# A fused cross-attention and mixture-of-experts kernel: three small pieces of work moved to other engines

## What was changed

Three parts. (1) The last feed-forward tile's hidden product is no longer split first and turned by a DMA: TensorE turns the float32 product into PSUM, and ScalarE and VectorE split it from there. (2) The second normalisation of token tiles 0 to 11 moves from VectorE to ScalarE, for which GpSimd computes a negated mean times the reciprocal root. (3) The output bias is no longer added by GpSimd to each tile of x: one product with a piece of the identity adds it to the first 77 rows of B (head 0's keys, whose probabilities sum to one), so its load comes earlier. In the scatter, the wait for the scaled tile moves behind the waits for earlier scatters.

```diff
@@ -272,7 +273,8 @@
         xn2t_mm, xn2t_ok, gate_mm, lg_ok = (sem(n) for n in ("xn2t_mm", "xn2t_ok", "gate_mm", "lg_ok"))
-        rt = sem("rt")
+        rt, nm_ok, pow_ok = sem("rt"), sem("nm_ok"), sem("pow_ok")
+        N2_ACT = NT - 4
         cut_ok, max8_ok = sem("cut_ok"), sem("max8_ok")
@@ -401,6 +405,7 @@
             load_x_all(1)
+            sp.dma_start(bo_b[:], bo.partition_broadcast(P)).then_inc(bo_in, 16)
             for g in range(2):
@@ -418,7 +423,6 @@
                 sp.dma_start(xn2_rows[rows, :], zero).then_inc(zero_out, 16)
-            sp.dma_start(bo_b[:], bo.partition_broadcast(P)).then_inc(bc_in, 16)
             sp.dma_start(gb_b[:], gbias.partition_broadcast(P)).then_inc(bc_in, 16)
@@ -469,6 +473,8 @@
+                if t == T_END:
+                    return
                 at_least(sp, w2_mm, t - 1)
@@ -551,18 +557,27 @@
                 even, odd = b_terms(2 * g, 0), b_terms(2 * g + 1, 1)
+                if g == 0:
+                    pe.wait_ge(bo_in, 16)
                 rest = b_terms(2 * g, 1)
...
                     end = i == len(even) - 1
-                    mm = b_product(*even[i], start=(i == 0), stop=(end and not rest))
+                    more = rest or g == 0
+                    mm = b_product(*even[i], start=(i == 0), stop=(end and not more))
                     if end:
-                        mm.then_inc(half_mm if rest else b_mm, 1)
+                        mm.then_inc(half_mm if more else b_mm, 1)
                     mm = b_product(*odd[i], start=(i == 0), stop=end)
...
                         mm.then_inc(b_mm, 1)
+                    if g == 0 and end:
+                        pe.wait_ge(half_mm, 1)
+                        for b in range(B):
+                            mm = pe.matmul(b_bank(0)[0:J, b], con[:, C_ID:C_ID + J], bo_b[:], start=False, stop=(b == B - 1),
+                                           skip_group_check=True)
+                        mm.then_inc(b_mm, 1)
                 if rest:
-                    pe.wait_ge(half_mm, 1)
+                    pe.wait_ge(half_mm, 2)
                     for i in range(len(rest)):
@@ -726,6 +741,16 @@
                 mm.then_inc(x0_mm, 1)
+
+            def end_turn():
+
+                pe.wait_ge(h_ok, 2 * NF)
+                for g, blocks in enumerate((range(4), range(4, HC))):
+                    for c in blocks:
+                        w = min(P, HID - c * P)
+                        mm = pe.transpose(ps[0:w, END_BANKS[g], (c % 4) * P:(c % 4 + 1) * P],
+                                          sg[:, T_END % 2, c * P:c * P + w], con[:, C_ID:C_ID + P])
+                    mm.then_inc(end_mm, 1)
@@ -798,13 +823,19 @@
                 at_least(pe, y_ok, t - 1)
-                pe.wait_ge(ht_in[t % 2], (t // 2) * 16 + 16)
+                if t == T_END:
+                    pe.wait_ge(endh_ok, 3)
+                    pe.wait_ge(endl_ok, 2)
+                else:
+                    pe.wait_ge(ht_in[t % 2], (t // 2) * 16 + 16)
                 for c in range(HC):
                     terms = ((c, 0), (HC + c, 0), (c, 1)) if c < HC - 1 else ((c, 0), (c, 1))
+                    if t == T_END and c == HC - 1:
+                        terms = ((c, 0), (None, 0), (c, 1))
                     for n, (block, pl) in enumerate(terms):
-                        mm = pe.matmul(ps[:, Y_BANKS[t % 2], 0:D], ht[:, t % 2, block, :],
-                                       weights(wbase + (pl * WC + W13C + c * D), D),
-                                       start=(c == 0 and n == 0), stop=(c == HC - 1 and n == 1))
+                        lhs = end_lo if block is None else ht[:, t % 2, block, :]
+                        mm = pe.matmul(ps[:, Y_BANKS[t % 2], 0:D], lhs, weights(wbase + (pl * WC + W13C + c * D), D),
+                                       start=(c == 0 and n == 0), stop=(c == HC - 1 and n == len(terms) - 1))
                 mm.then_inc(w2_mm, 1)
@@ -834,6 +865,8 @@
                     down(s - 2, eids.pop(s - 2) * (2 * WC))
+                if s == T_END:
+                    end_turn()
@@ -883,6 +916,13 @@
                 act.activation(x_h[:, i % 2], ps[:, 7, 0:D].rearrange("p (k t) -> p k t", k=KD), ACT.Copy).then_inc(xh_ok, 1)
+
+            def normalise2(i):
+                act.wait_ge(rstd_ok, i + 1)
+                stored(act, i - 2)
+                at_least(act, xn2t_mm, i - 1)
+                act.activation(xn2b[:, i % 2], x1b[:, i % 2], ACT.Identity, bias=nmr2[:, i % 2:i % 2 + 1],
+                               scale=rstd2[:, i % 2]).then_inc(xn2_ok, 1)
@@ -930,6 +970,8 @@
                     x_high(n + 1)
+                if on(n, LAG_XN2):
+                    normalise2(n - LAG_XN2)
                 if n == W_STEP:
@@ -1004,12 +1046,27 @@
+            def end_high(g):
+
+                act.wait_ge(end_mm, g + 1)
+                src = ps[:, END_BANKS[g], :].rearrange("p (c t) -> p c t", t=P)
+                if g == 0:
+                    act.activation(ht[:, T_END % 2, 0:4, :], src, ACT.Copy).then_inc(endh_ok, 1)
+                else:
+                    act.activation(ht[:, T_END % 2, 4, :], src[:, 0, :], ACT.Copy).then_inc(endh_ok, 1)
+                    act.activation(ht[0:P // 2, T_END % 2, 5, :], src[0:P // 2, 1, :], ACT.Copy).then_inc(endh_ok, 1)
+
             def weigh(t):
...
             def fstep(n):
+                if n == T_END + 1:
+                    weigh(n - 3)
+                    for g in range(2):
+                        end_high(g)
+                    return
                 if onf(n, 1):
@@ -1134,7 +1191,7 @@
                 dve.wait_ge(out_mm, i + 1)
-                dve.wait_ge(xb_ok, i + 1)
+                dve.wait_ge(xr_in[i % 2], (i // 2) * 16 + 16)
                 at_least(dve, x1_out[i % 2], (i // 2) * 16)
@@ -1351,15 +1408,13 @@
                     x_low(n + 1)
-                if on(n, LAG_XN2):
-                    normalise2(n - LAG_XN2)
                 if n == 0:
...
                     b_low(3)
-                    dve.wait_ge(bc_in, 48)
+                    dve.wait_ge(bc_in, 32)
                 for g in (3, 4):
@@ -1446,7 +1501,26 @@
+            def end_low(g):
+
+                src = ps[:, END_BANKS[g], :].rearrange("p (c t) -> p c t", t=P)
+                hi = ht[:, T_END % 2]
+                if g == 0:
+                    dve.wait_ge(end_mm, 1)
+                    dve.memset(hi[P // 2:P, 5, :], 0.0)
+                    dve.memset(end_lo[P // 2:P, :], 0.0)
+                    dve.wait_ge(endh_ok, 1)
+                    dve.tensor_tensor(hi[:, HC:HC + 4, :], src, hi[:, 0:4, :], ALU.subtract).then_inc(endl_ok, 1)
+                else:
+                    dve.wait_ge(endh_ok, 3)
+                    dve.tensor_tensor(hi[:, HC + 4, :], src[:, 0, :], hi[:, 4, :], ALU.subtract)
+                    dve.tensor_tensor(end_lo[0:P // 2, :], src[0:P // 2, 1, :], hi[0:P // 2, 5, :], ALU.subtract).then_inc(endl_ok, 1)
+
             def fstep(n):
+                if n == T_END + 1:
+                    for g in range(2):
+                        end_low(g)
+                    return
                 if onf(n, 1):
@@ -1546,21 +1620,25 @@
-            def bias(i):
-                pool.wait_ge(xr_in[i % 2], (i // 2) * 16 + 16)
-                pool.tensor_tensor(xrb[:, i % 2], xrb[:, i % 2], bo_b[:], ALU.add).then_inc(xb_ok, 1)
-
             def rstd(i):
                 pool.wait_ge(mv_ok, i + 1)
+                late = i >= N2_ACT
                 pool.tensor_tensor(ve2[:, i % 2], mv2[:, i % 2, 1:2], eps[:], ALU.add).then_inc(ve_ok, 1)
+                if not late:
+                    at_least(pool, xn2_ok, i - 1)
+                    pool.tensor_scalar(nmr2[:, i % 2:i % 2 + 1], mv2[:, i % 2, 0:1], -1.0, None, ALU.mult).then_inc(nm_ok, 1)
                 pool.wait_ge(ve_ok, i + 1)
-                pool.tensor_tensor(rstd2[:, i % 2], ve2[:, i % 2], mhalf[:, 0:1], ALU.pow).then_inc(rstd_ok, 1)
+                mm = pool.tensor_tensor(rstd2[:, i % 2], ve2[:, i % 2], mhalf[:, 0:1], ALU.pow)
+                if late:
+                    mm.then_inc(rstd_ok, 1)
+                else:
+                    mm.then_inc(pow_ok, 1)
+                    pool.wait_ge(pow_ok, i + 1)
+                    pool.wait_ge(nm_ok, i + 1)
+                    nm = nmr2[:, i % 2:i % 2 + 1]
+                    pool.tensor_tensor(nm, nm, rstd2[:, i % 2], ALU.mult).then_inc(rstd_ok, 1)
             def step(n):
-                if n == 2:
-                    pool.wait_ge(bc_in, 48)
-                if on(n, 2):
-                    bias(n - 2)
                 if on_w(n - 1):
@@ -1581,7 +1659,6 @@
                 step(n)
-            bias(NT - 1)
             pool.wait_ge(idx_ok, 1)
@@ -1607,13 +1684,13 @@
                 at_least(pool, s_out[t % 2], (t // 2) * 16)
-                pool.wait_ge(y_ok, t + 1)
...
                     pool.sem_inc(clear, 1)
+                pool.wait_ge(y_ok, t + 1)
```

(9 more changed lines are left out.)

## The computation

```python
# x: (2, 1024, 256)   ctx: (2, 77, 256)   16 heads of 64   9 experts, top 2, hidden 704
def attention(q, k, v, mask, Wq, Wk, Wv, Wo, bo):
    qh, kh, vh = heads_split(q @ Wq), heads_split(k @ Wk), heads_split(v @ Wv)
    dots = einsum('bhid,bhjd->bhij', qh, kh) * 64 ** -0.5
    attn = softmax(where(mask, -max, dots))
    return merge_heads(einsum('bhij,bhjd->bhid', attn, vh)) @ Wo + bo

def ffn(x):
    scores = sigmoid(x @ gate.T + bias)
    top_scores, selected = top_k(scores, 2)
    cw = weights of the two selected experts, normed to sum 1
    for e in range(9):
        h = silu(x @ w1[e].T) * (x @ w3[e].T)
        out = out + cw[:, e:e + 1] * (h @ w2[e].T)
    return out

x = x + attention(layernorm(x), ctx, ctx, mask, ...)
x = x + ffn(layernorm(x))
```

## Where the time went without the edit

| | before |
|---|---|
| time, median of 3 runs | 433.57 us (430.88 to 436.14) |
| the profiled execution: time, span | 432.89 us, 431.1 us |
| PE (TensorE) busy | 403.7 us, 94% |
| DVE (VectorE) busy | 288.5 us, 67% |
| ACT (ScalarE) busy | 242.9 us, 56% |
| POOL (GpSimd) busy | 257.7 us, 60% |
| the chain that ended last | PE 79%, DVE 8%, DMA 4%, issue 4%, ACT 3% |

### Profiler output for the unedited kernel

One profiled execution on the slowest core, in us unless ns is written; L12 is line 12 of the kernel. 1 busy time (PEld: TensorE's weight loads), 2 busy tenths in 40 slices (PEclk: granted clock), 3 DMA queues, 4 the chain that ended last, 5 costly groups with the idle time before them and its releaser, 6 DMA issues.

```text
span 431.1 us, 10124 instructions
## 1 busy us (share of the span) xinstructions
PE 403.7 (94%) x3165; PEld 304.6 (71%) x3165; DVE 288.5 (67%) x698; ACT 242.9 (56%) x426; POOL 257.7 (60%) x201
## 2 busy tenths in 40 slices
PE   7899899999999999886999999999999999999971
PEld 7676577787777877664766777777777777777750
DVE  1778899999999989989768856444444444444320
ACT  3769889798889844344637344444444444444320
POOL 6536979998999863345233646544555555555241
PEclk9999999999999999889999999999999999999996
DMA  8993355576575634137997999999999999999762
GB/s 267 377 301 100 93 189 158 158 210 173 151 226 155 178 111 131 50 102 214 180 139 135 130 144 138 142 155 133 152 141 142 141 141 124 146 145 151 106 104 24
DMA packets 107680, 66.39 MB, mean 154 GB/s; under 512 B 82416, under 2 KB 100720, under 8 KB 107632
## 3 DMA queue, kind: packets, MB, share of 16 engines
q1 hardware_dynamic: 99952, 55.26, 60.0%
q0 software_dynamic: 7680, 10.49, 18.1%
HBM read 36.23 MB, written 9.96 MB: 107 GB/s over the span
## 4 chain that ended last, share of the span: by engine, by line
PE 79%; DVE 8%; DMA 4%; issue 4%; ACT 3%; POOLq 0%; DVEq 0%; SPq 0%; ACTq 0%
PE ps L792 28%; PE ps L805 15%; PE ps L633 12%; PE ps L604 11%; PE ps L617 4%; DMA work<-work 3%; PE ps L515 2%; PE ps L599 2%; DMA w_all<-in_wk 1%; PE ps L527 1%; PE ps L643 1%; DVE work L1121 1%; PE ps L649 1%; DVE work L1068 1%; PE ps L588 1%
## 5 line engine op out<-in xcount | busy, mean ns | idle before, releaser
L792 PE MATMUL ps<-w_all,work 128*128 x960 | 150.3, 313 | 2.9 <-DVE work L1439 2.4
L792 PEld LDWEIGHTS ps<-w_all,work 128*128 128x128 f16 x960 | 93.5, 98 | 49.3 <-issue 3.6
L1617 POOL DMA_INDIRECT out_rows<-work,idx_all x40 | 63.7, 1594 | 95.7 <-ACT work L1010 70.2
L805 PE MATMUL ps<-w_all,work 128*128 x680 | 80.6, 273 | 3.4 <-DMA work<-work 3.4
L805 PEld LDWEIGHTS ps<-w_all,work 128*128 128x128 f16 x680 | 66.0, 98 | 14.9 <-issue 4.7
L1439 DVE SCALAR_TENSOR_TENSOR work<-ps,work 128x352 f32<-128x352 f32 x80 | 40.9, 522 | 48.3 <-PE ps L792 48.2
L1596 POOL DMA_INDIRECT work<-xn_rows,idx_all x40 | 51.6, 1290 | 32.4 <-issue 9.9
L1005 ACT ACTIVATE work<-work 128x704 f16<-128x704 f32 x40 | 31.6, 789 | 64.2 <-DVE work L1439 64.0
L1542 POOL TENSOR_TENSOR w_all<-stage,w_all 128x1088 f16<-128x1088 f32 x28 | 63.2, 2256 | 5.0 <-ACT w_all L875 5.0
L633 PE MATMUL ps<-w_all,work 128*128 128x256 f16 x320 | 55.9, 280 | 2.8 <-DVE work L1130 2.8
L604 PE MATMUL ps<-w_all 128*128 128x462 f16 (+1 forms) x288 | 57.4, 336 | 0.0
(11 more groups left out here) (144 smaller groups left out, 556.0 us busy)
## 6 DMA issues: line engine op xcount, KB each, us to landing
stage<-in_wt SPq DMA_DIRECT2D x36, 544.0 KB
work<-in_x SPq DMA_DIRECT2D x30, 128.0 KB, 3.6
out_rows<-work SPq DMA_DIRECT2D x18, 128.0 KB, 4.1
xn_rows<-work SPq DMA_DIRECT2D x18, 128.0 KB, 4.0
w_all<-in_x SPq DMA_DIRECT2D x1, 1536.0 KB, 13.7
work<-work SPq DMA_TRANSPOSE x79
w_all<-in_wk SPq DMA_DIRECT2D x2, 512.0 KB, 5.3
w_all<-in_wq SPq DMA_DIRECT2D x4, 256.0 KB, 7.2
```

The source lines that it names most:

```text
L792: mm = pe.matmul(ps[:, c, 0:half], xt[:, t % 2, block, :], weights(wbase + off, half), start=(k == 0 and n == 0), stop=(k == KD - 1 and n ...
L805: mm = pe.matmul(ps[:, Y_BANKS[t % 2], 0:D], ht[:, t % 2, block, :], weights(wbase + (pl * WC + W13C + c * D), D), start=(c == 0 and n == ...
L1617: pool.indirect_dma_start(out=acc, out_offset=bass.IndirectOffsetOnAxis(ap=idx_all[:, t:t + 1], axis=0), in_=yb[:, t % 2], in_offset=None, ...
```

## On the chip

New time over old: 0.9887, so faster.

| | before | after |
|---|---|---|
| time, median | 433.28 us (4 runs, 430.88 to 436.14) | 428.86 us (4 runs, 428.43 to 429.81) |
| ratio, 95% interval | | 0.9887 [0.9841, 0.9932] |
| profiled execution: time, span | 432.89, 431.1 us | 428.43, 426.6 us |
| VectorE busy | 288.5 us | 279.8 us |
| ScalarE busy | 242.9 us | 248.5 us |

The change takes 1.1% off, 4.4 us by the medians, where 1.8 us was forecast. The time lies inside the range given, 428.0 to 435.0 us, but in the band "faster by over 1%", to which the prediction gave a chance of 0.18. The interval of the ratio runs from 0.7 to 1.6% off, so the forecast of 0.4% lies outside it.

What follows compares the result with a forecast made beforehand. TensorE was taken to bound the kernel nearly everywhere. End -1.6, attention steps -1.2 and first step +1.0 sum to -1.8 us, giving 431.8 us, range 428.0 to 435.0.

Steps and rivals of the forecast that it cites:

- attention steps: Attention steps: moving a 589 ns operation per step from VectorE to ScalarE saves 1.2 us of 2.7 us idle.
- the end: Wait before the last down product and the last scatter after it: 1.6 us saved in all.
- The bias products: First step: two full-row float32 products ahead of the first copy of B lose about 1.0 us, wait included.
- routing and the feed-forward: Between attention and the end: feed-forward, over 200 us of TensorE work, stays as it is; routing gets no term.
- the weight load of the gate's turn: Attention steps: this load idles 2.7 us in total before starting, mostly behind VectorE's low part of the next tile.
- VectorE is almost full there: Attention steps: VectorE has almost no idle time, so losing a 589 ns operation per step helps save 1.2 us.
- the reordered waits: Last scatter: it starts almost 2 us after its tile is ready; the new wait order may save some of that.
- The turns: End: TensorE's float32 turns, put between the two down products it holds, take an estimated 0.8 us.
- that term: End: the last down product starts at about 417.7 us instead of 419.49, 1.8 us earlier.
- The discount: End: part of the 1.8 us may be lost because the scaled copy also waits for an earlier scatter.
- The strongest other side: Attention steps: ScalarE's added 0.6 us delays others, 0.3 us in each of a dozen steps; about 436 us; slower by over 1%: 0.08.

## Review

### Why the prediction was too small

The forecast was 1.8 us off the time, and 4.4 us came off (0.9887 [0.9841, 0.9932]). The direction, and the two places where time was to be saved, were right. The savings at both were put too small, and the reason given for one was wrong.

**The main cause** is two gains of about 2 us each. Nine attention steps took 80.54 us, before 82.40, and from the third-last down product to the last scatter the end took 8.64 us, before 10.87. The bias products take 1.1 us of that back. The rest between the two traces, 1.3 us, came off in routing and the feed-forward, where kernels that hardly differ are further apart than that. The end's gain shows in the times too: the kernel before with only the end changed took 0.9925 [0.9896, 0.9955] of before. The steps' gain is read from the traces. With the normalisation moved alone the time was 0.9995 [0.9962, 1.0028], no gain clear of noise.

**The attention steps.** The forecast was 1.2 us. It held that VectorE's list was almost full and was to lose one operation, and that the weight load of the gate's turn stood idle 2.7 us behind VectorE's low part. The trace's row for that load puts 2.6 of those 2.7 us down to no engine ("issue"), so the cause named was not in it; after, the idle time is 1.0 us. VectorE's list was full (95.0 of 99 us busy between 63 and 162 us), but this was not what made steps long. Five steps between 79 and 125 us took 9.49, 8.85, 9.04, 9.30 and 9.20 us. Into the long ones, or just ahead of them, falls a held VectorE operation, a tensor_scalar from SBUF to SBUF: the normalisation, 0.38 us by itself, took 2.16 and 1.30 us beside the subtraction of weights, and the nine-element operation on the gate logits took 0.61 and 0.37 us beside the bias addition, where it takes 0.17. The mean of 589 ns on which the forecast rested is a mix of held and free normalisations. In the step where nothing was held, 8.85 us passed with the normalisation on VectorE, just as after the change.

The proof is a pair of runs. With the bias in B and the normalisation left on VectorE the kernel took 439.19 us (ratio 1.0116), with nine-element operations of up to 2.14 us. With one more wait, that keeps GpSimd's subtraction behind that operation, it took 430.75 us (0.9921). VectorE's operations were the same in both, and in the second it was still busy 94.6 of 99 us, with steps of 8.85 to 8.88 us but one of 9.18. So the step that failed is "VectorE is almost full there": what counts is which operation of VectorE starts while GpSimd runs.

The change removed the twelve normalisations that could be held, and the bias additions. That the nine-element operation is not held either is luck, as nothing in the change aimed at it. In the trace after it starts 0.11 to 0.19 us before GpSimd's subtraction in seven of nine steps (in one it runs from 151.38 to 151.55 us, and the subtraction starts at 151.56), and in the other two just as one ends. GpSimd's two small extra operations ahead of its subtraction make up this margin, as it seems: in the run without them, with the normalisation on VectorE, five of nine were held. Either part by itself left half: with the bias left on GpSimd the steps still took 1.0 us more than after, and with the normalisation alone moved 0.9 us more. In both, two nine-element operations took 0.8 to 1.0 us, held to the end of a subtraction (in the first of them the subtraction ends at 81.12 us and the operation at 81.15).

The Trainium skill states the rule ("SBUF — State Buffer", section "Who interferes with whom"): a tensor_scalar in a two-port mode and a GpSimd operation exclude each other, and whoever comes second is blocked until the first has finished. The trace agrees: a held operation of 0.17 us by itself ended 0.03 us after GpSimd's (92.12 against 92.09 us), and the one with its input in PSUM was not held. Which mode an operation ran in, no trace shows.

**The end.** The forecast was 1.6 us: the last down product 1.8 us earlier, less something for the scaled copy's wait for an earlier scatter, plus something for the reordered waits. In the two traces it is 2.23 us, and in a run with only the end changed 2.57 us (8.30 us from the third-last down product to the last scatter instead of 10.87). The turns took 0.82 us, as estimated (0.8), and the last down product followed the one before it without a gap and ended 1.94 us earlier, counted from the third-last one. So that term was right. The discount was not: the scaled copy started 0.05 us after the product, so nothing was lost there, and from its end to the last scatter 1.53 us passed instead of 1.84.

The prediction did not see how much the order of the waits is worth by itself. With the last tile given back to the DMA and the waits left in the new order, the last scatter started 0.47 us after the copy, 1.37 us sooner than before. Of that run's 11.21 us from the third-last product to the last scatter, 1.57 us are its last product running longer. Without them it would be 9.64 us, an estimate, so the order alone gives about 1.2 us (1.37 less 0.13 of longer idling) and TensorE's turns 1.0 us on top of it. With the turns the last scatter comes so early that it waits for the earlier one.

TensorE's clock comes in as well, but not in the 2.23 us. TensorE no longer idles 2.6 to 2.8 us before the last down product. In the run with the DMA put back the granted clock was 0.57 after that idling, and the product took 3.60 us. It took 2.78 and 3.20 us in two other kernels with the DMA, and 2.03 us in the profile of before, at the full clock. How often the clock falls there, and so how much of the gain in the median time it is, no run counts.

**The bias products.** The forecast was 1.0 us lost in the first step. It was 1.10 us, 3.10 instead of 2.00 us between the turn and the copy, in the profile after and in the other kernels that have the bias in B. This term was right.

**Not forecast.** The prediction left routing and the feed-forward as they were. Between the last attention step and the third-last down product the trace after is 1.3 us shorter. In routing two bias additions used to run beside VectorE operations with both inputs in SBUF (0.87 against 0.43 us for a pair, 0.40 against 0.26 us). TensorE's second-last projection took 3.43 us, before 5.10 us with a part at the lower level of the clock. But it took 3.43 and 3.44 us also in two kernels that differ from before only in their end or in one wait, so this is chance of the one profile. The same stretch took 251.2 us before and 253.1 us with only the end changed, where nothing in it differs but the order of the scatters' waits, and from 249.9 to 254.8 us over all kernels. How much of the 1.3 us is due to the change is open, and no run isolated it.

**The strongest other side** was that ScalarE's extra 0.6 us a step would delay the others. It did not: no step after is longer than 8.88 us but the last, which took 9.60 us (before 9.76).

### What to carry to other kernels

Look at the longest of a small operation before its mean: 0.17 us that is once 2.1 us, and ends with another engine's operation, is a hold, and its cure is an order between the two engines or another engine for one of them, not less work. Read the trace again after the cure: the same added wait that took about 8.4 us off one kernel left the kernel before at a ratio of 1.0025, because a hold moved to another operation. Such a hold depends on where the two lists happen to stand, so taking work off GpSimd can lengthen VectorE's step: taking the bias off GpSimd made the steps 1.0 us shorter with the normalisation on ScalarE, and 7.6 us longer with it on VectorE. At the end of a kernel, look also at the order of waits ahead of the last transfer, and count for an idle TensorE what the product behind it may cost at the lower clock.

### What the runs showed of the hardware

- A VectorE tensor_scalar from SBUF to SBUF of 128x9 elements, 0.17 us alone, took up to 2.14 us when it started within a GpSimd tensor_tensor of 2.25 us, and ended with it within 0.05 us. A 128x256 one, 0.38 us alone, took up to 2.17 us. A tensor_tensor on 128x9 elements with one input in PSUM, started 0.01 us after the same GpSimd operation, took its usual 0.17 us.
- The reordered waits of the scatter: with the scaled copy's wait last, the last scatter started 0.47 us after that copy where the earlier scatter had landed long before, and 1.84 us after it in the old order. In the changed kernel it is 1.53 us, as the earlier scatter landed only at 417.15 us and the last one starts 2.1 us behind that.
- An idle stretch of 2.62 us of TensorE was followed by the full clock in one profile (17 matmuls in 2.03 us). In three others, idle stretches of 2.62, 2.62 and 2.75 us were followed by a mean granted clock of 0.74, 0.65 and 0.57 over 4 us (2.78, 3.20 and 3.60 us for the 17); by half-microsecond windows the clock fell between 0.2 us before the product's start and 1.2 us after it.
